# Graph network kernel: buffers of the P table, the norm's masks, clearing of the sums and loads rearranged

**Trace summary.** One profiled execution on the slowest core, in us unless ns is written; L12 is line 12 of the kernel. 1 busy time (PEld: TensorE's weight loads), 2 busy tenths in 40 slices (PEclk: granted clock), 3 DMA queues, 4 the chain that ended last, 5 costly groups with the idle time before them and its releaser, 6 DMA issues. The chain is left out here.

```text
span 4455.1 us, 95051 instructions
## 1 busy us (share of the span) xinstructions
PE 3263.5 (73%) x18290; PEld 2692.8 (60%) x18290; DVE 2678.9 (60%) x10867; ACT 1480.6 (33%) x4321; POOL 3238.9 (73%) x3426
## 2 busy tenths in 40 slices
PE   4788888888667777777767777777776777777766
PEld 3555566566446666666656666666665666666655
DVE  3677777877766666666654444444443555555555
ACT  3666666767432222222221211111111222222221
POOL 3777777777657777777767777777776777777775
PEclk8788877878778888788877777777776777777787
DMA  4333333333232222222222222222222222222222
GB/s 119 98 97 96 97 96 97 100 95 100 61 75 69 69 69 69 70 70 69 70 60 64 66 66 65 65 65 65 65 65 58 73 72 72 72 72 72 72 72 60
DMA packets 367560, 337.10 MB, mean 76 GB/s; under 512 B 165873, under 2 KB 299925, under 8 KB 367510
## 3 DMA queue, kind: packets, MB, share of 16 engines
q0 software_dynamic: 106496, 218.32, 19.1%
q1 hardware_dynamic: 257770, 115.05, 9.9%
q10 hardware_dynamic: 3244, 3.20, 0.3%
HBM read 303.71 MB, written 32.45 MB: 75 GB/s over the span
## 5 line engine op out<-in xcount | busy, mean ns | idle before, releaser
L740 POOL DMA_INDIRECT rows<-h_tab,idx_stage x2496 | 2367.6, 949 | 814.7 <-issue 688.9
L1228 PE MATMUL bank<-arena,rows 128*128 128x128 f32 x4992 | 1107.0, 336 | 867.5 <-DMA rows<-h_tab,idx_stage 808.7
L1228 PEld LDWEIGHTS bank<-arena,rows 128*128 128x128 f32 x4992 | 799.5, 218 | 1128.8 <-DMA rows<-h_tab,idx_stage 991.6
L1250 PE MATMUL bank<-arena,w_all 128*128 128x128 f32 x4992 | 1015.3, 389 | 2.5 <-ACT arena L1290 2.5
L740 POOL DMA_INDIRECT rows<-q_tab,idx_stage x832 | 799.7, 961 | 259.9 <-issue 230.8
L1250 PEld LDWEIGHTS bank<-arena,w_all 128*128 128x128 f32 x4992 | 972.9, 299 | 6.1 <-ACT arena L1290 3.1
L750 ACT CAST idx_stage<-src_c 128x4 int32 (+1 forms) x848 | 161.0, 191 | 2402.2 <-PE bank L1228 2305.0
L1396 DVE TENSOR_TENSOR acc<-acc,bank 128x16 f32 x2496 | 430.4, 172 | 655.5 <-PE bank L1250 380.4
L1377 DVE TENSOR_SCALAR arena<-iota_row,arena 128x128 f32<-128x128 f32 x1664 | 483.1, 370 | 15.2
L1290 ACT COPY arena<-bank 128x512 f32<-128x512 f32 x624 | 360.8, 578 | 0.0
L840 PE MATMUL bank<-ident,rows 128*128 128x128 f32 x832 | 208.0, 326 | 158.9 <-DMA rows<-q_tab,idx_stage 155.3
(11 more groups left out here) (200 smaller groups left out, 3948.1 us busy)
## 6 DMA issues: line engine op xcount, KB each, us to landing
rows<-h_tab,idx_stage POOLq DMA_INDIRECT x2496
arena<-reset_tab SPq DMA_DIRECT2D x104, 256.0 KB
arena<-h_tab SPq DMA_DIRECT2D x416, 64.0 KB
h_tab<-arena SPq DMA_DIRECT2D x209, 64.0 KB, 2.0
p_ring<-p_tab SPq DMA_DIRECT2D x832, 12.0 KB
rows<-q_tab,idx_stage POOLq DMA_INDIRECT x832
arena<-fac_tab SPq DMA_DIRECT2D x832, 0.8 KB
arena<-rel_tab SPq DMA_DIRECT2D x208, 48.0 KB
```

The costliest lines, as they stand in the source:

```text
L740: pool.indirect_dma_start(rows[:, t, :], None, table, bass.IndirectOffsetOnAxis(ap=idx_stage[:, t:t + 1], axis=0)).then_inc(row_landed[t], 16)
L1228: last = nc.tensor.matmul(banks[c][:, t * P:(t + 1) * P], rows[:, slot * GROUP + t, :], onehot[:, c, t, :], start=(t == 0), stop=True, ski ...
L1250: last = nc.tensor.matmul(banks[4 + q][:, 0:2 * GROUP * WINDOW].rearrange("p (t n) -> p t n", n=WINDOW), w_here[:, r * P:(r + 1) * P], z_s ...
```

**Starting point.**

| what | value |
|---|---|
| time, median of 3 | 4456.65 us |
| profiled execution: time, span | 4456.81 us, 4455.1 us |
| busy share PE, VectorE, ScalarE, GpSimd | 73%, 60%, 33%, 73% |
| first block, edge gathers (first start to last start) | to 113.0 us; 113.0 to 1165.1 us |
| norm block, first instruction of GpSimd to last of ScalarE | 1192.79 to 1258.67 us |
| convolution gathers, first start to last start | 1265.6 to 4428.5 us |
| one indirect gather on GpSimd, start to start, in the edge sweep | 1.25 us (0.94 us busy, 0.30 us issue) |
| first block, period of a chunk from 68 to 104 us | about 5.1 us |
| norm block, reciprocal of the 128x392 factors on VectorE | 2.60 us |

**Task.**

```python
src, dst = edge_index                      # 106,250 edges, 6,250 nodes, 128 features, dst sorted
# layer 0: edge network, max over incoming edges, batch norm
feat = concatenate([x[dst], x[src] - x[dst]], axis=-1)
m = mish(feat @ W1 + b1) @ W2 + b2
agg = segment_max(m, dst, num_segments=6250); agg = where(isneginf(agg), 0.0, agg)
x1 = layernorm(x + batchnorm(agg) * gamma + beta)
# three relational convolutions: mean over the edges of each of 8 types
res = x1 @ res_w + res_b; h = x1
for W, root, bias in layers:
    xw = einsum("nd,rdo->rno", h, W)
    msg = xw[edge_type, src] / max(counts[edge_type * n + dst], 1.0)
    h = res + relu(segment_sum(msg, dst, n) + h @ root + bias)
out = layernorm(x1 + h)
```

**Patch.**

- First block: part buffers of P go from two to four, and so do the buffers of what is left over; the buffers of q lie in `rows`. The edge sources are loaded from ScalarE's queue, most of x from SyncE's. GpSimd casts sources and types to float instead of ScalarE. The steps on the order of edges move to later chunks.
- Gathers: the last four groups stand outside the loop, the tile without edges has no gather, and the tile that has 10 edges gathers 10 rows. VectorE stages the first 16 index columns in one copy; ScalarE made four.
- Edge sweep: the merge is a scalar_tensor_tensor that adds b2 and takes the maximum. The convolution weights are loaded in this sweep, no longer in the norm block.
- Norm block: the mask is one pass of VectorE without GpSimd; the reciprocal of the factors stands ahead of the last statistics. ScalarE clears `acc2` there, and the other buffer of sums at the start of a convolution sweep.

```diff
-        p_stored = [sem(f"p_stored{k}") for k in range(2)]
+        p_stored = [sem(f"p_stored{k}") for k in range(4)]
...
-        scratch = w_all[:, 0:SPLIT * CHUNK + 2 * CHUNK]
-        p_parts = scratch[:, 0:SPLIT * CHUNK].bitcast(BF16).rearrange("p (k t c d) -> p k t c d", k=2, t=GROUP, c=SPLIT)
-        q_rows = scratch[:, SPLIT * CHUNK:].rearrange("p (k t d) -> p k t d", k=2, t=GROUP)
+        p_parts = w_all[:, 0:2 * SPLIT * CHUNK].bitcast(BF16).rearrange("p (k t c d) -> p k t c d", k=4, t=GROUP, c=SPLIT)
+        q_rows = rows[:, 0:2 * GROUP, :].rearrange("p (k t) d -> p k t d", k=2)
+        left_more = rows[:, 2 * GROUP:4 * GROUP, :].rearrange("p (k t) d -> p k t d", k=2)
...
+        def load_edges(engine, i):
+
+            table, edges = ((dst_i, dst), (src_i, src), (type_i, edge_type))[i]
+            engine.dma_start(table[:, 0:WHOLE, :],
+                             edges[0:WHOLE * P * P].rearrange("(a q e) -> q a e", q=P, e=P)).then_inc(ints_landed[i], 16)
+            engine.wait_ge(pads_ready, 1)
+            engine.dma_start(table[0:FULL - WHOLE * P, WHOLE, :],
+                             edges[WHOLE * P * P:FULL * P].rearrange("(q e) -> q e", e=P)).then_inc(ints_landed[i], 16)
+            engine.dma_start(table[FULL - WHOLE * P:FULL - WHOLE * P + 1, WHOLE, 0:TAIL],
+                             edges[FULL * P:E].rearrange("(a e) -> a e", a=1)).then_inc(ints_landed[i], 16)
+
+        def load_x(engine, i):
+
+            a, b = PIECES[i]
+            engine.dma_start(x_all[:, a:b, :], x[a * P:b * P, :].rearrange("(t p) d -> p t d", p=P)).then_inc(x_landed[i], 16)
 
         with nc.Block() as block:
             @block.sync
             def _(sp):
-                for i, (table, edges) in enumerate(((dst_i, dst), (src_i, src), (type_i, edge_type))):
-                    sp.dma_start(table[:, 0:WHOLE, :],
-                                 edges[0:WHOLE * P * P].rearrange("(a q e) -> q a e", q=P, e=P)).then_inc(ints_landed[i], 16)
-                    if i == 0:
-                        sp.wait_ge(pads_ready, 1)
-                    sp.dma_start(table[0:FULL - WHOLE * P, WHOLE, :],
-                                 edges[WHOLE * P * P:FULL * P].rearrange("(q e) -> q e", e=P)).then_inc(ints_landed[i], 16)
-                    sp.dma_start(table[FULL - WHOLE * P:FULL - WHOLE * P + 1, WHOLE, 0:TAIL],
-                                 edges[FULL * P:E].rearrange("(a e) -> a e", a=1)).then_inc(ints_landed[i], 16)
-                    if i == 0:
-                        sp.dma_start(w_pq[:, P:2 * P], w1[D:2 * D, :]).then_inc(w1_landed, 16)
-                        sp.dma_start(w1a[:, :], w1[0:D, :]).then_inc(w1_landed, 16)
-                        sp.dma_start(b1_rows[:, :], b1.rearrange("(a n) -> a n", a=1).to_broadcast([P, P])).then_inc(b1_landed, 16)
+                load_edges(sp, 0)
+                sp.dma_start(w_pq[:, P:2 * P], w1[D:2 * D, :]).then_inc(w1_landed, 16)
+                sp.dma_start(w1a[:, :], w1[0:D, :]).then_inc(w1_landed, 16)
+                sp.dma_start(b1_rows[:, :], b1.rearrange("(a n) -> a n", a=1).to_broadcast([P, P])).then_inc(b1_landed, 16)
+                load_x(sp, 1)
+                load_edges(sp, 2)
+                sp.wait_ge(consts_ready, 1)
+                sp.dma_start(span_tab[COLS:COLS + 2 * GROUP].rearrange("(a n) -> a n", a=1), past_end[:, :]).then_inc(span_stored, 16)
+                sp.wait_ge(span_ready, 1)
                 with nc.allow_non_contiguous_dma("one value per tile, rows of 256 bytes"):
-                    sp.wait_ge(consts_ready, 1)
-                    sp.dma_start(span_tab[COLS:COLS + 2 * GROUP].rearrange("(a n) -> a n", a=1), past_end[:, :]).then_inc(span_stored, 16)
-                    sp.wait_ge(span_ready, 1)
                     sp.dma_start(span_tab[0:COLS].rearrange("(a q) -> q a", q=P), lo_c).then_inc(span_stored, 16)
+                    load_x(sp, 2)
+                    load_x(sp, 3)
+                    sp.wait_ge(tail_ready, 1)
+                    sp.dma_start(x_all[0:N - TILES_X * P, TILES_X, :], x[TILES_X * P:N, :]).then_inc(x_landed[len(PIECES)], 16)
                     sp.wait_ge(span_stored, 32)
...
+                pool.wait_ge(ints_landed[1], 48)
+                pool.tensor_copy(src_f, src_i).then_inc(cast_ready, 1)
+                pool.wait_ge(ints_landed[2], 48)
+                pool.tensor_copy(type_f, type_i).then_inc(cast_ready, 1)
                 pool.memset(hot[:, :, :], 0.0)
                 pool.memset(p_ring[:, :, :], 0.0)
 
                 def third_part(c):
 
-                    k, n = c % 2, width(c) // P
+                    n = width(c) // P
                     pool.wait_ge(p1_made, c + 1)
-                    pool.tensor_tensor(p_parts[:, k, 0:n, 2, :], left[:, k, 0:n, :], p_parts[:, k, 0:n, 1, :],
+                    pool.tensor_tensor(p_parts[:, c % 4, 0:n, 2, :], left_of(c), p_parts[:, c % 4, 0:n, 1, :],
                                        ALU.subtract).then_inc(p2_made, 1)
                     pool.memset(acc[:, c * CHUNK:c * CHUNK + n * P], -BIG)
                     pool.memset(cnt[:, c * CHUNK:c * CHUNK + n * P], 0.0)
-                for c in range(2):
+                for c in range(5):
...
-                    if c >= 2:
-                        dve.wait_ge(p2_made, c - 1)
-                    nc.vector.tensor_tensor(left[:, k, 0:n, :], banks[4 + k][:, 0:n * P].rearrange("p (t d) -> p t d", d=P),
+                    if c >= 4:
+                        dve.wait_ge(p2_made, c - 3)
+                    nc.vector.tensor_tensor(left_of(c), banks[4 + k][:, 0:n * P].rearrange("p (t d) -> p t d", d=P),
                                             b1_rows[:, None, :].to_broadcast([P, n, P]), ALU.add).then_inc(left_ready, 1)
...
-                for i, (a, b) in enumerate(PIECES):
-                    act.dma_start(x_all[:, a:b, :], x[a * P:b * P, :].rearrange("(t p) d -> p t d", p=P)
-                                  ).then_inc(x_landed[i], 16)
-                act.wait_ge(tail_ready, 1)
-                act.dma_start(x_all[0:N - TILES_X * P, TILES_X, :], x[TILES_X * P:N, :]).then_inc(x_landed[len(PIECES)], 16)
-                act.wait_ge(ints_landed[1], 48)
-                nc.scalar.copy(src_f, src_i).then_inc(cast_ready, 1)
-                act.wait_ge(ints_landed[2], 48)
-                nc.scalar.copy(type_f, type_i).then_inc(cast_ready, 1)
+                load_x(act, 0)
+                load_edges(act, 1)
+                nc.scalar.preload_act_table_set("natural_log_exp_and_others")
...
-                        if c >= 2:
-                            act.wait_ge(p_stored[k], 16 * (c // 2))
-                        nc.scalar.copy(p_parts[:, k, 0:n, 0, :], left[:, k, 0:n, :]).then_inc(p0_made, 1)
+                        if c >= 4:
+                            act.wait_ge(p_stored[c % 4], 16 * (c // 4))
+                        nc.scalar.copy(p_parts[:, c % 4, 0:n, 0, :], left_of(c)).then_inc(p0_made, 1)
...
-                    if not isinstance(i, int):
+                    if later(i, 1):
                         pool.wait_ge(reader_done, (i - 1) * SLOTS + g + 1)
                     stand(pool)
                     for t in range(g * GROUP, (g + 1) * GROUP):
-                        pool.indirect_dma_start(rows[:, t, :], None, table,
-                                                bass.IndirectOffsetOnAxis(ap=idx_stage[:, t:t + 1], axis=0)
-                                                ).then_inc(row_landed[t], 16)
+                        n = edges_of(i * SLOTS * GROUP + t) if isinstance(i, int) else P
+                        if n:
+                            pool.indirect_dma_start(rows[0:n, t, :], None, table,
+                                                    bass.IndirectOffsetOnAxis(ap=idx_stage[0:n, t:t + 1], axis=0)
+                                                    ).then_inc(row_landed[t], 16)
             body(0)
-            with pool.Fori(1, GROUPS // SLOTS) as i:
+            with pool.Fori(1, GROUPS // SLOTS - 1) as i:
                 body(i)
+            body(GROUPS // SLOTS - 1)
+
+        def edges_of(tile):
+
+            return max(0, min(P, E - tile * P))
+
+        def stage_first(dve):
+
+            nc.vector.tensor_copy(idx_stage[:, :], src_c[:, 0:SLOTS * GROUP]).then_inc(idx_ready, SLOTS)
...
+                        if isinstance(s, int) and SLOTS <= s < SLOTS + LAYERS:
+
+                            n = s - SLOTS
+                            sp.dma_start(w_all[:, n * R * P:(n + 1) * R * P].rearrange("p (r n) -> p r n", n=P),
+                                         conv_w[n].rearrange("r d n -> d r n")).then_inc(landed, 16)
+                            sp.dma_start(root_all[:, n * P:(n + 1) * P], conv_root[n]).then_inc(landed, 16)
                     run_steps(sp, step, GROUPS, 2, SLOTS)
+                    sp.dma_start(resw_sb[:, :], res_w).then_inc(landed, 16)
+                    sp.wait_ge(landed, 16 * (1 + 2 * LAYERS))
...
```

(107 more changed lines are left out.)

4 lines of the change are left out of this document (2 added, 2 removed).

**Outcome.** Faster: a run takes 0.77% less time than it did.

The changed kernel takes 4419.99 us (median of 4 runs, 4419.55 to 4421.37); with one run more, the kernel before stands at 4454.8 us. The ratio is 0.9923, 95% interval 0.9906 to 0.9940: faster by about 35 us, 0.8%. The forecast was 4419 us in 4404 to 4434.

What follows compares the result with a forecast made beforehand. The prediction took GpSimd's issue of gathers to bound the four sweeps; savings of 23 (first block), 6.6 (norm), 5 (gathers) and 3 us (staging) summed to 38 us, for 4419 us, range 4404 to 4434.

Steps and rivals of the forecast that it cites:

- Gathers issued by GpSimd bound the sweeps, and their pace stays: Four sweeps: GpSimd issues one gather after another, and the change leaves that pace alone.
- The danger that was named: Edge sweep: heavier VectorE merge stretches 832 gathers by 0.06 us each, losing 50 us, about 4469 us; called unlikely.
- The first block starts 12 us earlier: First block: with the casts on GpSimd, ScalarE copies x sooner and the chunks start about 12 us earlier.
- Four buffers take the period of a chunk from 5.1 to about 3.7 us, 11 us in all: First block: four buffers remove ScalarE's wait for P stores; 8 chunks times 1.4 us is 11 us.
- Start and buffers together: First block: the earlier chunk start and the shorter chunk period together give 23 us.
- 6.6 us in the norm's statistics: Norm block: mask passes without GpSimd take 1.50 us each, saving 9.2 us, less 2.6 us for the reciprocal.
- One gather less in each sweep, 5 us: Sweeps: one gather of 1.25 us less in each of four gives 5 us.
- 3 us from staging the first indices on VectorE: Sweeps: VectorE staging the first indices gives perhaps 1 us per sweep, 3 us in all.
- The weights' load in the edge sweep and the clearing by ScalarE cost nothing: Edge sweep: load runs beside gathers with four groups of lead. Norm block: clearing falls into ScalarE's waiting time. No cost.
- the total of 38 us: Whole kernel: 23 first block, 6.6 norm, 5 gathers and 3 staging sum to 38 us.

**Why the prediction was right.**

The cause of the gain: the kernel is a row of stretches, each paced by one engine and closed by a barrier. The change shortened what stands between the gather sweeps, and took one gather from each sweep. The medians differ by 35 us, the two traces by 37.0. Half of that lies in the first block, which works out the tables q and P 512 nodes (a chunk) at a time: the first gather starts at 94.06 us instead of 112.98. The largest single part is the four buffers for the parts of P, in place of two. With two buffers put back alone, ScalarE again waited 27.6 us for stores of P, the first gather started at 105.92 us where the changed kernel has 91.8 and 94.1 in two traces, and the kernel took 4438.0 us, a ratio of 0.9941 to the kernel before on that chip against 0.9923.

Point by point:

- **Gathers issued by GpSimd bound the sweeps, and their pace stays.** Right. A gather takes 960 ns in the edge sweep (961 before) and 948 in the convolutions (949 before). The danger that was named, a heavier merge that slows 832 gathers and costs 50 us, did not come true: the merge went from 168 to 230 ns and the sweep did not grow.
- **The first block starts 12 us earlier.** Right at its start and wrong in what it was worth. The first product came 14.1 us earlier (12.51 against 26.66 us) and ScalarE's second copy of x 11.9 us earlier (15.49 against 27.36), but this step took it for granted that the whole row of chunks moves along. SyncE, which now issues most of x until 26.0 us and small tables behind it, put out the first store of q only at 31.5 us, ScalarE waited 7.25 us for that buffer, and at the fourth chunk 8.6 us were left. Two runs show it. With the loads and casts put back alone the first product came 9.9 us later than in the changed kernel, but the first gather at 97.3 us, only 3 to 7 us behind it. With the last pieces of x issued behind the first stores of q, the fourth chunk came 5.3 us earlier than in the changed kernel, the first gather at 84.96 us, and the ratio to the kernel before was 0.9904.
- **Four buffers take the period of a chunk from 5.1 to about 3.7 us, 11 us in all.** Right in mechanism and near in size. The last chunks went at about 3.4 us, and as forecast the two buffers of q held them next, with waits of 1.1 to 1.7 us. But not every chunk gained: the ninth started 8.6 us after the eighth, where it had been 5.5. TensorE stood 5.2 us for GpSimd's steps on the order of edges, which the change moves behind the fifth chunk, and ScalarE then 4.12 us for a store of q. All seven traces with the steps there show 8.2 to 8.7 us between these two chunks; the prediction had no term for it, and no run moved the steps alone. Between the traces the chunks from the fifth on gave 9 us; taking two buffers away cost 12 to 16 us at the first gather. Start and buffers together were put at 23 us and gave 17.7 to the end of the block's work: 8.6 instead of 12 at the start, 9 instead of 11 behind it.
- **6.6 us in the norm's statistics.** Right. With the mask made in one pass of VectorE, without GpSimd, it is 21.5 us from the last merge to the aggregate; it was 28.5. With the mask back on GpSimd alone it was 29.0 us, and VectorE waited 1.52 us ahead of each pass from the second on. The two engines hold each other up, and which of them shows it differs: in the kernel before VectorE's passes took 2.49 and 4.33 us and GpSimd's last three masks 4.06, in the run with the mask back VectorE's took 1.46 us and GpSimd's 4.64, against 3.41 us for the first mask, which had no pass beside it. The Trainium skill, page "SBUF — State Buffer", section "Who interferes with whom", says that a VectorE instruction with two inputs in SBUF contends with a GpSimd instruction that reads SBUF, and that "Issue order, not op shape, decides who blocks." The traces agree with the first: 1.46 us for a pass without GpSimd in the way, 2.49 beside its mask, and 1.50 us for the one pass that ran beside GpSimd's memset, which reads nothing. They do not settle the second: VectorE's first pass started 0.05 us ahead of GpSimd's second mask in both kernels, yet before VectorE took longer (4.33 us) and in the run with the mask back GpSimd (4.64 us). That the passes would run at 1.50 us was read from this one row, and it held.
- **One gather less in each sweep, 5 us.** Right in mechanism; the sum of the four sweeps from first to last gather fell by 7.9 us. Beyond the 5.0 us this is no more than executions differ by (below). Issuing all gathers again cost 9.0 us by the medians and 7 us by the ratios, with an interval of 7.6 us to either side of each ratio, so that it does not tell 5 us from 9. A part that the prediction did not have is the tail: from the last edge gather to the norm's first instruction it is 25.7 us, 2 us less than the 27.7 of the kernel before. Whether the fewer rows of the last tile made it shorter stays open, as the run with two buffers for P, which has the same gathers, had 29.0 us.
- **3 us from staging the first indices on VectorE.** Only in part seen. At the start of the edge sweep it gave 1.2 us (6.5 to 5.3 us from the block's last work to the first gather), since the copy of the indices no longer stands behind a table load of ScalarE. The gaps between the convolutions gave 1.3 us in one pair of traces, but in the traces with the new staging single gaps lie between 17.6 and 20.2 us, so this is within their spread.
- **The weights' load in the edge sweep and the clearing by ScalarE cost nothing.** Right so far as the traces show: gathers keep 1.25 us through the load but for two of 1.43 and 1.39 us, and the clearing in the norm ended at 1181.0 us, 7.7 us ahead of ScalarE's square root. Neither was tried alone.

So the total of 38 us was met by 37.0 in the traces and 35 in the medians, but partly by luck: an overestimate of 5 us in the first block met with 5 us that had not been counted, 2.9 in the sweeps and 2.1 in the tail of the edge sweep, and separate executions of the same code differ by as much.

**What to carry to other kernels.**

Cut the time into stretches at its barriers, and price a change in each stretch from the wait that ends last there. An earlier start of one engine is worth only what the next shared queue lets through: when loads move to another engine's queue, look at which stores stand behind them in that queue's order and how many buffers they hold. When the passes of two engines over a tile hold each other up, as VectorE's and GpSimd's did here (2.49 us against 1.46), splitting the work between them gains nothing; one row in which the other engine is out of the way tells what the pass costs alone. And steps that are moved out of one engine's way can land in another's: the steps on the order of edges made TensorE wait 5.2 us at their new place.

**What the runs showed of the hardware that was not expected.**

- The pace of the gathers differs between executions of the same code. The first convolution took 1040.04 us over 830 intervals in one trace of the changed kernel (1.2531 us each) and 1044.23 us (1.2581 us each) in the run with the mask back, whose convolutions are the same. Over the four sweeps the six traces without the empty tile's gather lie between 4167.2 and 4178.3 us. This may be a good part of the 18 us by which four runs of the changed kernel differed on one chip (4416.43 to 4434.24).
- TensorE's clock moves the first block by some us. A chunk's product of 16 matmuls took 1.95 us at a granted clock of 1.00 (the level of 2.4 GHz) and 3.62 us at 0.50 (1.2 GHz). The fifth chunk took 3.62 us in the changed kernel, started at 48.62 us, and 1.95 us in the run with the mask back, started at 46.78 us, with the same code in this block.
